# Gated cross-attention and SwiGLU block: the last chunk's down products by tile, its residual in three pieces

**Trace summary.** One profiled execution on the slowest core, in us unless ns is written; L12 is line 12 of the kernel. 1 busy time (PEld: TensorE's weight loads), 2 busy tenths in 40 slices (PEclk: granted clock), 3 DMA queues, 4 the chain that ended last, 5 costly groups with the idle time before them and its releaser, 6 DMA issues.

```text
span 73.1 us, 1978 instructions
## 1 busy us (share of the span) xinstructions
PE 64.1 (88%) x682; PEld 44.8 (61%) x682; DVE 57.0 (78%) x153; ACT 53.5 (73%) x144; POOL 59.6 (82%) x92
## 2 busy tenths in 40 slices
PE   4999679989998885989989998999999999899940
PEld 4997558656755552535746766758659557547830
DVE  1397863999999979899999789698697494796640
ACT  6003699999999977997588489489588898969000
POOL 5489797977979998999999968959969998769800
PEclk9999999999999999999999999999999999999999
DMA  0889999999940000000000400300302203003034
GB/s 11 279 243 341 388 401 403 381 387 388 386 175 11 4 9 0 0 0 0 0 0 0 153 0 0 144 0 0 144 0 76 76 0 144 0 0 148 0 144 144
DMA packets 5338, 9.10 MB, mean 125 GB/s; under 512 B 721, under 2 KB 1361, under 8 KB 5329
## 3 DMA queue, kind: packets, MB, share of 16 engines
q1 hardware_dynamic: 5328, 8.98, 34.2%
HBM read 6.88 MB, written 2.10 MB: 123 GB/s over the span
## 4 chain that ended last, share of the span: by engine, by line
PE 55%; ACT 19%; DVE 11%; issue 8%; POOL 3%; DVEq 1%; ACTq 0%
PE ps_v L323 12%; ACT probs L380 11%; PE ps_x L207 6%; PE ps_t L222 5%; PE ps_s L276 4%; PE ps_s L277 4%; ACT xcT L372 4%; PE ps_s L237 3%; DVE x1T_lo L510 3%; POOL hT_lo L661 3%; PE ps_t L272 3%; PE ps_s L246 3%; PE ps_x L276 3%; PE ps_v L277 3%; PE ps_v L276 3%
## 5 line engine op out<-in xcount | busy, mean ns | idle before, releaser
L661 POOL TENSOR_TENSOR hT_lo<-hT,hT_hi 128x512 f16<-128x512 f32 x15 | 17.4, 1159 | 3.8 <-ACT hT_hi L408 3.8
L520 DVE TENSOR_TENSOR hT<-act_g,ps_s 128x512 f32<-128x512 f32 x16 | 10.8, 681 | 5.3 <-ACT act_g L399 5.3
L399 ACT ACTIVATE act_g<-ps_v 128x512 f32<-128x512 f32 x16 | 9.5, 601 | 4.9 <-PE ps_v L277 4.9
L380 ACT ACTIVATE probs<-ps_s,negmax,rstd 128x64 f32<-128x64 f32 x32 | 12.5, 407 | 0.0
L643 POOL TENSOR_SCALAR x1n<-x,negmean,rstd 128x128 f32<-128x128 f32 x22 | 9.7, 453 | 0.2
L323 PE MATMUL ps_v<-wd_half,hT_hi 128*128 128x128 f16 x68 | 9.3, 219 | 0.4 <-POOL hT_lo L661 0.4
L408 ACT CAST hT_hi<-hT 128x512 f16<-128x512 f32 x15 | 9.2, 613 | 0.5 <-DVE hT L520 0.5
L323 PE MATMUL ps_v<-wd_half,hT_lo 128*128 128x128 f16 x68 | 9.3, 219 | 0.0
L491 DVE SCALAR_TENSOR_TENSOR x<-ps_v,rrec,x_sb 128x128 f32<-128x128 f32 x32 | 8.9, 342 | 0.4 <-PE ps_v L258 0.2
L276 PE MATMUL ps_s<-x1T_hi,wu 128*128 128x512 f16 x24 | 9.1, 380 | 0.2 <-DVE hT_whole L520 0.2
L277 PE MATMUL ps_s<-x1T_lo,wu 128*128 128x512 f16 x24 | 9.1, 379 | 0.0
(11 more groups left out here) (73 smaller groups left out, 151.7 us busy)
## 6 DMA issues: line engine op xcount, KB each, us to landing
x_sb<-in_x SPq DMA_DIRECT2D x8, 256.0 KB, 4.8
keys<-in_keysT SPq DMA_DIRECT2D x8, 256.0 KB, 6.5
values_sb<-in_vals SPq DMA_DIRECT2D x8, 256.0 KB, 7.9
out_y<-y SPq DMA_DIRECT2D x7, 256.0 KB, 2.0
out_y<-y SPq DMA_DIRECT2D x2, 128.0 KB, 1.7
wg_int<-in_w_gate SPq DMA_DIRECT2D x1, 192.0 KB, 8.0
wu_int<-in_w_up SPq DMA_DIRECT2D x1, 192.0 KB, 8.0
wd_int<-in_w_down SPq DMA_DIRECT2D x1, 192.0 KB, 8.0
```

Source lines behind the costliest of these rows:

```text
L380: op = act.activation(probs[:, c % 2, t, :], ps_s[c % 2][:, t * S:(t + 1) * S], ACT.Exp, scale=rstd1[:, i:i + 1], bias=negmax[:, c, t:t + ...
L399: act.activation(act_g[:, n % 3], ps_g[n % 3][:], ACT.Silu, scale=GATE_SCALE).then_inc(silu_done, 1)
L520: dve.tensor_tensor(hidden(n), act_g[:, n % 3], ps_u[n % 2][:], ALU.mult).then_inc(h_done, 1)
L661: pool.tensor_tensor(hT_lo[:, m % 6], hidden(n), hT_hi[:, m % 6], ALU.subtract).then_inc(h_lo_done, 1)
```

**Timings so far.**

| what | value |
|---|---|
| time, median of 3 runs | 75.16 us (74.87 to 75.24) |
| the profiled execution, its own time | 75.22 us |
| its span in the profile | 73.1 us |
| TensorE (PE) busy | 64.1 us (88%) |
| GpSimd (POOL) busy | 59.6 us (82%) |
| VectorE (DVE) busy | 57.0 us (78%) |
| ScalarE (ACT) busy | 53.5 us (73%) |
| granted TensorE clock | 1.0 of full speed |

**Task.**

```python
x = x + tanh(g_xattn) * attention(layernorm(x), ctx, ctx)      # causal, 64 sequences of 64 rows, d = 128
x = x + tanh(g_ffn) * ffn(layernorm(x))

def ffn(x):                                                    # 128 -> 384 -> 128, integer weights / 127
    h = silu(x @ w_gate.T) * (x @ w_up.T)
    return h @ w_down.T
```

**Modification.** In the last chunk, tile 2 keeps `ps_t` and tile 3 gets `ps_x`, a bank that held gate products before. The last two units are multiplied tile by tile in another order: unit 23 for tiles 0 to 2, unit 22 for tiles 0 to 2, then both for tile 3. TensorE reports three times, after tile 1, tile 2 and tile 3. VectorE adds the last residual in three pieces: tiles 0 and 1 together, tile 2, tile 3. The two stores stay as they were, one after tiles 0 and 1 and one after tiles 2 and 3. The counts of finished units that ScalarE and VectorE wait for are written without the order table; their values are the same for the units that they are used with.

```diff
         def down_bank(c, t):
-            return ps_t if c == LAST and t >= 2 else ps_d[c % 2]
+            if c == LAST and t >= 2:
+                return (ps_t, ps_x)[t - 2]
+            return ps_d[c % 2]
...
-            def down(n):
+            def wait_for_down(n):
...
+            def down_of_tile(n, t):
+                c, k = n // HID, n % HID
                 if is_split(n):
                     i = split_index(n) % 6
                     passes = ((hT_hi[:, i], wd_half), (hT_lo[:, i], wd_half))
                 else:
                     passes = ((hidden(n), wd),)
+                for i, (part, w) in enumerate(passes):
+                    first = i == 0 and k == 0 and (t == 0 or c == LAST and t >= 2)
+                    mm = pe.matmul(down_bank(c, t)[:, t * P:(t + 1) * P], part[:, t * P:(t + 1) * P], w[:, k, :],
+                                   start=first, stop=(n == (UNITS - 2 if c == LAST else HID * c + HID - 1)), skip_group_check=True)
+                return mm
+
+            def down(n):
+                wait_for_down(n)
                 for t in range(TILES):
...
+                    mm = down_of_tile(n, t)
                 mm.then_inc(down_done, 1)
+
+            def last_downs():
+                wait_for_down(UNITS - 1)
+                for t in range(3):
+                    down_of_tile(UNITS - 1, t)
+                wait_for_down(UNITS - 2)
+                for t in range(3):
+                    mm = down_of_tile(UNITS - 2, t)
+                    if t >= 1:
+                        mm.then_inc(tile_down_done, 1)
+                down_of_tile(UNITS - 1, 3)
+                down_of_tile(UNITS - 2, 3).then_inc(tile_down_done, 1)
...
-            for n in DOWN_ORDER[HID * (LAST - 1):]:
+            for n in range(HID * (LAST - 1), UNITS - 2):
                 down(n)
+            last_downs()
...
+            def last_residual2():
+                dve.wait_ge(tile_down_done, 1)
+                dve.scalar_tensor_tensor(out=y[:, LAST, 0:2, :], in0=down_bank(LAST, 0)[:, 0:2 * P].rearrange("p (j d) -> p j d", j=2),
+                                         scalar=down_scale[:, 0:1], in1=x1[:, LAST, 0].rearrange("p d j -> p j d"),
+                                         op0=ALU.mult, op1=ALU.add).then_inc(y_done, 1)
+                for t in (2, 3):
+                    dve.wait_ge(tile_down_done, t)
+                    op = dve.scalar_tensor_tensor(out=y[:, LAST, t, :], in0=down_bank(LAST, t)[:, t * P:(t + 1) * P],
+                                                  scalar=down_scale[:, 0:1], in1=x1[:, LAST, 1, :, t % 2],
+                                                  op0=ALU.mult, op1=ALU.add)
                 op.then_inc(y_done, 1)
```

More of the change, by code:

```diff
@@ L128, in build @@
         gate_done, up_done, silu_done, h_done = sem("gate_done"), sem("up_done"), sem("silu_done"), sem("h_done")
-        down_done, half_down_done, y_done = sem("down_done"), sem("half_down_done"), sem("y_done")
+        down_done, tile_down_done, y_done = sem("down_done"), sem("tile_down_done"), sem("y_done")
         mean_m2_1 = bn1[:].rearrange("p c a (j s) -> p (c a j) s", j=2)
@@ L155, in hidden @@
             return hT_whole[:, n // HID % 2] if n % HID == 0 else hT[:, (2 * (n // HID) + n % HID - 1) % 4]
-        DOWN_ORDER = list(range(UNITS - 2)) + [UNITS - 1, UNITS - 2]
-        def downs_until(n):
-            return DOWN_ORDER.index(n) + 1
         def down_bank(c, t):
-            return ps_t if c == LAST and t >= 2 else ps_d[c % 2]
+            if c == LAST and t >= 2:
+                return (ps_t, ps_x)[t - 2]
+            return ps_d[c % 2]
         block = stack.enter_context(nc.Block())
@@ L319, in down @@
                     passes = ((hidden(n), wd),)
-                for t in range(TILES):
[L321 to L326, removed]
-                mm.then_inc(down_done, 1)
+                for i, (part, w) in enumerate(passes):
[5 more added lines that the diff above has]
+                wait_for_down(n)
+                for t in range(TILES):
+                    mm = down_of_tile(n, t)
+                mm.then_inc(down_done, 1)
+            def last_downs():
[9 more added lines that the diff above has]
+                down_of_tile(UNITS - 2, 3).then_inc(tile_down_done, 1)
             pe.wait_ge(warm_ready, 1)
@@ L406, in hidden_high_part @@
                 if m >= 6:
-                    act.wait_ge(down_done, downs_until(SPLIT[m - 6]))
+                    act.wait_ge(down_done, SPLIT[m - 6] + 1)
                 act.copy(hT_hi[:, m % 6], hidden(n)).then_inc(h_hi_done, 1)
@@ L518, in up_times @@
                     else:
-                        dve.wait_ge(down_done, downs_until(n - 2 * HID))
+                        dve.wait_ge(down_done, n - 2 * HID + 1)
                 dve.tensor_tensor(hidden(n), act_g[:, n % 3], ps_u[n % 2][:], ALU.mult).then_inc(h_done, 1)
             def residual2(c):
-                if c < LAST:
-                    dve.wait_ge(down_done, HID * (c + 1))
+                dve.wait_ge(down_done, HID * (c + 1))
                 for a in range(2):
[L526 to L530, removed]
                     op = dve.scalar_tensor_tensor(out=y[:, c, 2 * a:2 * a + 2, :],
@@ L534, in residual2 @@
                                                   op0=ALU.mult, op1=ALU.add)
-                    if c == LAST and a == 0:
-                        op.then_inc(y_done, 1)
+                op.then_inc(y_done, 1)
+            def last_residual2():
[8 more added lines that the diff above has]
+                                                  op0=ALU.mult, op1=ALU.add)
                 op.then_inc(y_done, 1)
@@ L580, in _ @@
                     low_part(c + 1)
-            residual2(LAST)
+            last_residual2()
         @block.gpsimd
```

**Outcome.** The edit saved 0.56% of the run time.

The changed kernel took 74.88 us in the median (74.23 to 75.41), the kernel before 75.25 us beside it (74.80 to 75.63). The ratio is 0.9944, with a 95% interval of 0.9919 to 0.9969: faster by 0.42 us, between 0.23 and 0.61.

A forecast was written before the change was run, and what follows sets the result against it. The prediction took the last chunk's chain of low part, product, residual and store to set the end. An earlier first residual (0.23 us) less the third piece (0.12) gave 0.1 us gained: 75.05 us, within 74.75 to 75.3.

The forecast's parts named there:

- The chain in the last chunk: Last chunk: GpSimd makes block 22's low part, TensorE multiplies it, VectorE adds the residual, the store lands; 0.1 us gain forecast.
- TensorE reaches the last low part's products sooner, and the first residual starts 0.23 us earlier: Last chunk: float32 block 23's tile 3, 0.22 us, moves behind; first residual starts at about 69.75 instead of 69.98.
- The stall that the prediction named as the strongest way to end slower: Third piece's wait not overlapping, TensorE stalling on the new waits: 0.23 given back, some 0.2 added, 75.4 us; slower 0.07.
- VectorE issues the pieces 0.40 and 0.26 us apart, and the last ends 0.1 us sooner: Last residual on VectorE: pieces issue at 69.75, 70.15 and 70.41; the last ends at 70.75 against 70.86.
- The change is a gain of 0.23 less 0.12 for the third piece: Last chunk: earlier first residual gains 0.23 us, VectorE's third piece costs 0.12, leaving 0.1 us gained.
- The stores are unchanged and only start 0.1 us sooner: End of the last chunk: two stores of 128 KB each stay as they were; the second starts 0.1 us sooner.
- What lies outside the span stays as it is: Outside the 73.1 us span: unstated assumption; the 0.1 us gain was applied to the time without a term for this part.
- 0.1 us is less than the spread, so most likely the same: Whole kernel: 0.1 us is 0.15% of the time, under the earlier spread of 74.87 to 75.24; same 0.80, faster 0.13.

**Why the prediction was half right.**

The kernel took 74.88 us, inside the range of 74.75 to 75.3 that was stated, but this is partly luck: the forecast gain was 0.1 us, the measured one 0.42, and the range was wide enough to hold a term that the sum did not have. The chain in the last chunk was forecast rightly; what lies outside the span was not thought of.

The main cause of the measured 0.42 us (0.23 to 0.61) is double. The new order of TensorE shortens the last chunk by 0.17 to 0.21 us. The third residual piece makes VectorE's program one instruction longer (154 for 153, the other engines unchanged), and that takes about 0.35 us off the difference between the time and the span (2.17 to 1.82 in the median); a single idle instruction behind the last residual of the kernel before does the same. Together that is 0.52 to 0.56 us, within the interval. With the new order alone the kernel gained 0.25 and 0.22 us in two sets of runs (intervals that reach from 0.56 to a loss of 0.06), with the idle instruction alone 0.50 us (0.29 to 0.72). With both, 6 runs gained 0.96 us (0.66 to 1.27), more than the two add up to; that rest stays open.

- **TensorE reaches the last low part's products sooner, and the first residual starts 0.23 us earlier.** Right. With tile 3 of the float32 unit moved behind, the first residual starts 1.60 us behind the first product of unit 21 instead of 1.83. The stall that the prediction named as the strongest way to end slower did not come: all products end 2.07 us behind that product instead of 2.01. In the trace GpSimd delivers the low part at 69.12 us (67.95 + 1.17), TensorE loads the first weights behind it at 69.17 and starts the product at 69.24. For unit 21, where TensorE sat idle until the low part came, the load was at 68.05 and the product at 68.06. So moving more float32 work behind could win about 0.06 us more at best, which was not tried.
- **VectorE issues the pieces 0.40 and 0.26 us apart, and the last ends 0.1 us sooner.** Right: 69.66, 70.06 and 70.32, and an end 2.60 us behind the first product of unit 21 against 2.71. The 0.26 was an estimate from the first residual's pieces. In the Trainium skill, "VectorE: DVE Perf Modes", the section on the TRN2 errata gives 120 cycles and, at one element a cycle, one for each element at 0.96 GHz for a PSUM source, an estimate of 0.26 us for 128 elements and 0.39 for 256; the trace agrees in the time from issue to issue, with 0.26 and 0.40, while the recorded durations are 0.34 and 0.48.
- **The change is a gain of 0.23 less 0.12 for the third piece.** The sum came out, but the pieces are no counterpart of the order. With the new order and two pieces, the second residual waits for the last products (they end at 2.07 us), not for VectorE: it starts 0.50 us behind the first, where VectorE alone would need 0.40. It ends at 2.58 us, and the third piece makes that 2.60: the piece costs 0.12 and fills a wait of 0.10. With the old order the three pieces end at 2.82, 0.11 later than two. In the last chunk the order gives everything and the pieces give nothing.
- **The stores are unchanged and only start 0.1 us sooner.** Nearly. From the end of the last residual to the last landing it took 1.46 us before and 1.40 after. All traces fall in line: 1.46 to 1.49 us in the four where the residuals that release the two stores end 0.39 us apart, 1.39 to 1.41 in the seven where they end 0.50 us or more apart, whatever the order. That the second store meets the first one's data would explain it; this was not tried by itself.
- **What lies outside the span stays as it is.** This was left unsaid and is the step that failed. The prediction took 0.1 us off the whole time of 75.16, as if the 2.1 us between the span of 73.1 and the profiled time of 75.22 were fixed. With a single idle instruction at the end of VectorE's program, that difference fell from 2.17 (2.11 to 2.24) to 1.82 us (1.77 to 1.86), and the time by 0.50 us (0.29 to 0.72), with nothing else changed but an unused element for it to fill. With two it was 1.93. The new order alone left it at 2.17, the three pieces in the old order brought it to 1.80.
- **0.1 us is less than the spread, so most likely the same.** The spread of single runs is real: spans of the changed kernel lie between 72.4 and 73.6 us in 19 runs, and the traces put it ahead of the last chunk (first product of unit 21 at 68.06 in one, 68.36 in another, with the same program). But 0.42 us stood out from it: the interval ends at 0.23. The prediction does not say how small a gain still counts as the same; the chance of 0.13 for faster was low for one clear of zero, because the sum held a term too few.

Why one VectorE instruction more takes this time away stays open, and so, strictly, does the side of the span on which it goes. In the traces an 8 KB transfer on an instruction queue follows the span, at 1.63 to 1.91 us with 153 VectorE instructions and at 1.08 to 1.44 with more. That speaks for the end of the program; what the transfer is for, and whether the end waits for it, no trace shows. An instruction more on another engine, or elsewhere in VectorE's program, was not tried. The Trainium skill, "Runtime: NRT & Kernel Launch", says in its section on instruction fetch mechanics that engines refill their instruction memory in blocks of 256 instructions and that a taken branch to a place outside the blocks at hand waits for a fetch. By that rule the place of the last instructions within a block could matter; no run here shows that this is what happens, or what it would cost.

**What to carry to other kernels.**

Before an operation is split or an instruction added, compare the measured time with the span as well as the two spans: a gain can lie outside the records, where no view of the chain shows it, and an idle instruction on the same engine was the control that found it here. When a chain ends in a product, a residual and a store, move the products that the first residual does not need behind those that it does; splitting the residual can pay only where its engine would otherwise wait longer for the rest than the cut costs (here a wait of 0.10 us and a cost of 0.12). For effects of a few tenths, measure from an event at the start of the changed stage, which repeats to 0.02 us here while the spans of the changed kernel differ by up to 1.2 us in one set of runs.

**What the runs showed of the hardware that was not expected.**

- The device time less the span is no constant: 2.11 to 2.24 us with 153 VectorE instructions, 1.76 to 1.87 with 154, 1.87 to 2.00 with 155, in all 184 runs for which both numbers are known.
- A residual piece of 128x128 costs 0.26 us from issue to issue and one of 128x256 0.40, so two in place of one keep VectorE 0.12 us longer. With the old order the cut made the last residual end 0.11 us later; with the new order, where VectorE would have waited for TensorE, 0.02.
- The last store lands 1.46 to 1.49 us behind its residual when the residual that released the store before it ended 0.39 us earlier, and 1.39 to 1.41 when it ended 0.50 us or more earlier.
